# Expert tiles of two 64-slot halves in place of one 128-slot tile

## The chip, the cores and the metric

The kernel runs on one core of one Trainium2 chip. The metric is the time of one execution on the device, in microseconds (us); lower is better.

## The reference

T = 1024 rows (4 x 256) of width H = 256 go through four blocks, each added to the rows under a gate (the tanh of a scalar).

```
x = x + tanh(g_xattn[0]) * attention0(layernorm(x), ctx)     # softmax of a normalised similarity
x = x + tanh(g_ffn[0])   * experts0(layernorm(x))            # 8 experts, width 688, top 2 by a softmax
x = x + tanh(g_xattn[1]) * (0.6 * sigmoid(si + sj + b) + 0.4 * layernorm(x))
x = x + tanh(g_ffn[1])   * (experts1(xn) + shared(xn))       # xn = layernorm(x); 15 experts, width 176, top 2
# an expert: silu(x @ gate.T) * (x @ up.T) @ down.T, times its routing weight; shared: one such for every row
```

All products are in fp32.

## The kernel before, in words

Everything is in one program with an instruction stream written out by hand for each engine: `sync` (loads and stores), `gpsimd` (indirect gathers and scatters), `scalar`, `vector`, `tensor`. Semaphores order them. `mix[0]` is the first expert stage (stage 0: 8 experts), `mix[1]` the second (stage 1: 15 experts and a shared one).

**Routing.** `route` picks two experts for each row. Each expert gets a run of slots, rounded up to whole tiles of P = 128 slots; `ranks` (TensorE) counts rows by expert, `inverse` (TensorE, from one-hots that VectorE makes) finds for each slot its row. The number of tiles is a bound that holds for any input, `most_tiles`: S0 = 23 for stage 0 and S1 = 30 for stage 1. `m.owner` holds the expert of each tile. `split_shares` and `sum_shares` bring the routing weight of each slot of stage 0 into slot order, with 16 more one-hots at L911.

**A tile.** GpSimd gathers its 128 rows into `x_in` (`gather`, L387). TensorE turns them (`turn_x`, L1072: two transposes of 128 x 128 into PSUM), VectorE copies them to `xT` (`copy_xT`, L960). TensorE multiplies by gate and up (`gate_up0`, L1245; `gate_up1`, L1285): the turned rows are the stationary operand, 128 x 128, and the weights move past, in `wgu` at an offset that `owner` gives. In stage 0 it goes by two halves c of the width 688, each with gate and up and two contraction chunks: 8 products with 344 moving columns. In stage 1 it is 2 products with 352. ScalarE takes the tanh (`tanh_half`, L561, L566), VectorE makes the hidden rows in two operations (`hidden`, L940 and L944, L950 and L954), TensorE turns them (`turn_h`, L1216, 6 or 2 transposes), ScalarE and VectorE copy them to `hT` (L572, L931), TensorE multiplies by the down weights in `wdn` (`down`, L1225, 6 or 2 products with 256 moving columns). ScalarE copies the result to `y_sb` (L587, L655) and GpSimd scatters it: adding into `sums` in stage 0 (L395), into `results` in stage 1 (L399).

**Order.** On TensorE, `step0(s)` is `turn_h(s)`, `gate_up0(s+1)`, `turn_x(s+2)`, `down0(s)`. `step1(s)` is `turn_h(s)`, `gate_up_slots(s+2)`, `turn_x(s+3)`, `down(s)`; the last four steps of stage 1 and four ahead of its routing are the shared expert's. On VectorE `step0(s)` is `copy_hT(s)`, the first half of `hidden(s+1)`, `copy_xT(s+2)`, the second half.

**Weights.** All eight experts of stage 0 fit in SBUF: `wgu` and `wdn`. Four are loaded at the start, four once tile 1 has been gathered; `sync` counts them in order in `w0_order` (`mark_expert`, L315), and `gate_up0` waits for its own expert. The weights of stage 1 are loaded over those of stage 0 as these are done with, after `most_tiles(k)` tiles.

Of the kernel before, what the change touches and what calls it, by code (L numbers as in the profile page):

```python
# [14 lines left out]
P = 128  # L15
B, N, H, D = 4, 256, 256, 64
T = B * N
# [3 lines left out]
KH = H // P  # L21
E0, F0 = 8, 688
E1, F1 = 15, 176
SHARED = 0


def most_tiles(experts):

    return min(experts * (T // P), (2 * T + (P - 1) * experts) // P)
# [5 lines left out]
FC0, FC1 = 120, 96  # L35
# [22 lines left out]
C_NH = C_SLOT + S1  # L58
# [25 lines left out]
def build(nc, x, xt, small, vecs, router, const_f, const_h, gu0, wd0, gu1, wd1, out):  # L84
# [16 lines left out]
    with ctx:  # L101
# [3 lines left out]
        def sem(name):  # L105
# [4 lines left out]
        xs = sb("xs", [P, NT, H])  # L110
        xn = sb("xn", [P, NT, H])
        edge = sb("edge", [P, NT, H])
# [13 lines left out]
        keys = edge[:].rearrange("d (b q) n -> d b q n", q=2)  # L126
        xT_all = xn[:].rearrange("p (b k) n -> p b k n", k=KH)
# [34 lines left out]
        xnT = wgu[:, free + 2 * NT * H:free + 3 * NT * H].rearrange("p (i h) -> p i h", h=H)  # L162

# [9 lines left out]
        w0_order = sem("w0_order")  # L173
# [12 lines left out]
        pure_onehots, shares_ready, shares_turned, shares_done = (  # L186
            sem("pure_onehots"), sem("shares_ready"), sem("shares_turned"), sem("shares_done"))
# [10 lines left out]
                   "lt": E1 * E1, "scmp": S1 * (E1 - 1), "place": 2 * NT, "c12": 2 * NT, "rest": 2 * NT, "share": S0, "lo": 2 * NT, "hi": 2 * NT,  # L198
# [27 lines left out]
        class Mixture:  # L226


            def __init__(m, n, experts, tiles, chunks, wide, ahead):
# [26 lines left out]
                m.half = sem(f"half{n}")  # L256
                W, k2 = experts, 2 * NT
                m.oh, m.w12 = work("oh", 2, NT, W), work("w12", 2, NT, W)
                m.L2, m.R2 = (work(x, NT, W) for x in ("L2", "R2"))
                m.top, m.which = work("top", NT, 8), work("which", NT, 8, dt=u32)  # L260
                m.v1, m.v2 = m.top[:, :, 0], m.top[:, :, 1]
                m.A = work("A", NT + 1, W, dt=fp16)
# [6 lines left out]
                m.lt = work("lt", W, W)  # L269
                m.filled, m.tl = work("filled", W, dt=i32), work("tl", W, dt=i32)  # L270
                m.base, m.incl = work("base", W), work("incl", W)
                m.scmp, m.ownf = work("scmp", tiles, W - 1), work("ownf", tiles)
                m.owner = work("owner", tiles, dt=i32)
# [3 lines left out]
        split = xn[:].bitcast(fp16).rearrange("p i h -> p (i h)")[:, 0:2 * NT * 3 * S0].rearrange(  # L277
# [5 lines left out]
        def steps(step, total):  # L283

            for s in range(total):
                step(s, s % RING)

# [172 lines left out]
        def _(act):  # L460
# [114 lines left out]

            m = mix[0]
            tanh_half(m, 0, 0)

            def step0(s, r):
# [4 lines left out]
                if s == 0:  # L584
# [3 lines left out]
                                     scale=share[:, s:s + 1]).then_inc(m.y_copied, 1)  # L588

# [47 lines left out]
            for i in range(NS):  # L637
                copy_hT(m1, i, i % 2)
                if i + 2 < NS:
                    act_on_shared(i + 2)  # L640
                copy_z(i, i)
                if i == 1:
                    route_exps(m1)
            tanh_half(m1, NS, 0)
            tanh_half(m1, NS + 1, 1)

            def step1(s, r):
# [3 lines left out]
                if s < m1.S:  # L651
# [3 lines left out]
                    nc.scalar.activation(y_sb[:, r, :], psum[7][:, 0:H], ACT.Copy).then_inc(m1.y_copied, 1)  # L655
                else:
# [6 lines left out]
        def _(dve):  # L663
# [140 lines left out]
            def route(m):  # L804
# [3 lines left out]
                slots = cf[:, C_SLOT:C_SLOT + S1]  # L808
# [35 lines left out]
                else:  # L844
# [4 lines left out]
                then(nc.vector.tensor_scalar(m.filled, m.ranks[:, NT, :], float(P - 1), None, ALU.add))  # L849
                then(nc.vector.tensor_scalar(m.tl, m.filled, 7, None, ALU.logical_shift_right))  # L850
# [4 lines left out]
                    out=m.R2, in0=m.base.unsqueeze(1).to_broadcast([P, NT, E]), scalar=float(P),  # L855
# [11 lines left out]
                for i in range(2 * NT):  # L867
# [8 lines left out]
                    m.scmp[0:1], cf[0:1, C_SLOT:C_SLOT + m.S].unsqueeze(2).to_broadcast([1, m.S, E - 1]),  # L876
                    m.incl[0:1, 0:E - 1].unsqueeze(1).to_broadcast([1, m.S, E - 1]), ALU.is_ge))
# [27 lines left out]
            def split_shares(m):  # L905

                c12 = m.c12.rearrange("p k i -> p (k i)")
                for i in range(2 * NT):
                    if i == NT:
                        copy_xT(m, 0, 0)  # L910
                    nc.vector.tensor_scalar(lo1[:, i, :], ch[:, H_LO:H_LO + P], m.lo[:, i:i + 1], None,  # L911
                                            ALU.is_equal).then_inc(pure_onehots, 1)
# [5 lines left out]
                for q in range(3):  # L918
                    nc.vector.tensor_tensor(split[:, :, q], hi1[:, :, 0:S0],
                                            parts[:, q].unsqueeze(2).to_broadcast([P, 2 * NT, S0]),  # L920
                                            ALU.mult).then_inc(shares_ready, 1)

            def sum_shares():
                dve.wait_ge(shares_turned, 1)
                nc.vector.tensor_reduce(out=share, in_=turned.rearrange("p (q s) -> p s q", q=3), axis=X,
                                        op=ALU.add).then_inc(shares_done, 1)
# [34 lines left out]

            m = mix[0]
            split_shares(m)
            hidden(m, 0, 0, m.half)
            sum_shares()
            copy_xT(m, 1, 1)

            def step0(s, r):
# [65 lines left out]

            copy_xT(m1, 0, 0)
            copy_xT(m1, 1, 1)
            dve.wait_ge(m1.h_made, NS)
            hidden(m1, NS, 0, m1.half)
            copy_xT(m1, 2, 0)
            hidden(m1, NS + 1, 1, m1.half)  # L1040

            def step1(s, r):
                if s < m1.S - 3:
                    copy_xT(m1, s + 3, (r + 1) % 2)
                if s < LATE - 2:
                    hidden(m1, s + (NS + 2), r % 2, m1.half)

# [19 lines left out]
        def _(pe):  # L1067
# [133 lines left out]

            def turn_x(m, t, r):
# [3 lines left out]
                for k in range(KH):  # L1206
                    last = turn(psum[6][:, k * P:(k + 1) * P], x_in[:, r, k * P:(k + 1) * P])
                last.then_inc(m.xT_done, 1)

            def turn_h(m, s, r):  # L1210
# [3 lines left out]
                for j in range(m.chunks):  # L1214
                    bank, col = (4, j * P) if j < 4 else (5, (j - 4) * P)
                    last = nc.tensor.transpose(psum[bank][0:m.wide, col:col + P],  # L1216
# [205 lines left out]
```

## Time and profile before

| | |
|---|---|
| median of 3 runs | 398.61 us (396.7 to 400.75) |
| the profiled execution | 396.49 us |
| its span, first to last instruction | 394.5 us |
| mean granted clock of TensorE, share of full | 0.905 |
| TensorE matmul busy, share of the span | 88% |

Engines: PE is TensorE's matmul, PEld its weights load, which overlaps it; DVE is VectorE, ACT ScalarE, POOL GpSimd, SP the queue of loads and stores. L12 is line 12 of the kernel. `MATMUL ... x16` counts passes: an fp32 product of the code is two passes, a transpose one. The profile models the end of a matmul, so durations overlap and the distance between starts is its pace. Times are from the start of the span.

### The profile page before, as it was taken

What the parts mean: (1) busy time and instruction counts of PE and PEld (TensorE: products, weight loads), DVE (VectorE), ACT (ScalarE), POOL (GpSimd) and SP (SyncE); (2) the same over time, 40 slices, a digit from 0 to 9 for tenths busy, and PEclk for the clock granted to TensorE, in tenths of its full rate; (3) what the DMA queues carried; (4) which work ended last, traced back from release to release, by engine and by line L of the source; (5) the groups of instructions that cost most, each with busy time, mean ns of one, the idle gap of its engine ahead of it and who ended that gap; (6) DMA issues with size and microseconds to landing.
All of it is one profiled execution on the core that took longest, in us unless ns stands there. A gap on an engine that the chain in (4) does not pass through costs nothing.

```text
span 394.5 us, 5334 instructions
## 1 busy us (share of the span) xinstructions
PE 346.3 (88%) x1544; PEld 255.9 (65%) x1544; DVE 178.3 (45%) x590; ACT 121.1 (31%) x310; POOL 137.2 (35%) x138
## 2 busy tenths in 40 slices
PE   8966599999999999999999999039849999999991
PEld 6635556777777777777777777028625777777760
DVE  2678884323333234233333231883753444333337
ACT  1555101222223222222223222563512333333341
POOL 0012051224323323242221313230662777777320
PEclk9995579999999999999999999555866999999996
DMA  7999849981322621213537931411011333344136
GB/s 246 332 293 284 260 148 324 296 246 34 42 40 38 194 34 27 40 29 40 180 82 227 282 75 13 120 53 56 0 53 40 108 99 103 98 104 106 55 127 232
DMA packets 22384, 50.89 MB, mean 129 GB/s; under 512 B 2920, under 2 KB 12392, under 8 KB 21336
## 3 DMA queue, kind: packets, MB, share of 16 engines
q1 hardware_dynamic: 14680, 35.78, 28.8%
q0 software_dynamic: 7296, 13.90, 16.0%
q10 hardware_dynamic: 384, 0.89, 0.7%
q8 instruction: 15, 0.25, 0.3%
q14 instruction: 9, 0.07, 0.1%
HBM read 39.29 MB, written 11.27 MB: 128 GB/s over the span
## 4 chain that ended last, share of the span: by engine, by line
PE 79%; DVE 10%; DMA 6%; ACT 2%; issue 2%; POOL 1%; DVEq 0%; POOLq 0%; SPq 0%
PE bank L1245 27%; PE bank L1225 22%; PE bank L1285 12%; PE bank L1216 5%; PE bank L1072 5%; PE bank L1132 2%; PE bank L1080 2%; DMA sums<-y_sb,route_dst 2%; DVE st L684 2%; DMA x_in<-rows,route_tok 2%; DMA wgu<-results 1%; DVE z L762 1%; DVE xs L982 1%; PE bank L1152 1%; POOL fs L375 1%
## 5 line engine op out<-in xcount | busy, mean ns | idle before, releaser
L1245 PE MATMUL bank<-wgu,xT 128*128 x368 | 110.4, 453 | 0.8 <-DVE xT L960 0.7
L1225 PE MATMUL bank<-wdn,hT 120*128 (+2 forms) x428 | 104.3, 383 | 3.9 <-ACT hT L572 3.9
L1245 PEld LDWEIGHTS bank<-wgu,xT 128*128 128x128 f32 x368 | 68.1, 190 | 33.3 <-issue 1.4
L1225 PEld LDWEIGHTS bank<-wdn,hT 120*128 120x128 f32 (+1 forms) x428 | 76.7, 190 | 16.2 <-issue 4.4
L387 POOL DMA_INDIRECT x_in<-rows,route_tok x53 | 52.0, 981 | 83.5 <-PE bank L1072 62.6
L395 POOL DMA_INDIRECT sums<-y_sb,route_dst x23 | 36.4, 1581 | 79.5 <-ACT y_sb L587 47.5
L960 DVE COPY xT<-bank 128x256 f32<-128x256 f32 x53 | 22.5, 424 | 69.7 <-PE bank L1072 69.7
L561 ACT ACTIVATE th<-bank 128x344 f32<-128x344 f32 x46 | 21.0, 457 | 95.5 <-PE bank L1245 95.5
L940 DVE SCALAR_TENSOR_TENSOR hh<-th,bank 128x344 f32<-128x344 f32 x46 | 23.4, 508 | 54.9 <-ACT th L561 54.9
L1285 PE MATMUL bank<-wgu,xT 128*128 x120 | 43.8, 490 | 1.5 <-DVE xT L960 1.5
L399 POOL DMA_INDIRECT results<-y_sb,route_dst x30 | 29.6, 986 | 16.5 <-ACT y_sb L655 9.5
L572 ACT ACTIVATE hT<-bank 96x256 f32<-96x256 f32 (+1 forms) x61 | 27.8, 456 | 6.6 <-PE bank L1216 6.6
L931 DVE TENSOR_SCALAR hT<-bank 120x256 f32<-120x256 f32 x23 | 9.8, 425 | 41.2 <-PE bank L1216 41.2
L1285 PEld LDWEIGHTS bank<-wgu,xT 128*128 128x128 f32 x120 | 21.7, 202 | 9.9 <-issue 4.2
L587 ACT ACTIVATE y_sb<-bank,route_share 128x256 f32<-128x256 f32 x23 | 10.9, 474 | 54.7 <-PE bank L1225 51.6
L1072 PEld LDWEIGHTS bank<-cf,x_in 128*128 128x128 f32 x106 | 15.3, 147 | 18.6 <-issue 6.3
L566 ACT ACTIVATE th<-bank 128x176 f32<-128x176 f32 x38 | 12.1, 318 | 43.6 <-PE bank L1285 43.6
L1072 PE MATMUL bank<-cf,x_in 128*128 128x128 f32 x106 | 21.3, 284 | 4.1 <-DMA x_in<-rows,route_tok 4.1
L944 DVE TENSOR_TENSOR hh<-hh,bank 128x344 f32<-128x344 f32 x46 | 23.6, 512 | 1.6
L1216 PE MATMUL bank<-cf,hh 128*120 128x128 f32 x138 | 18.9, 272 | 0.9 <-DVE hh L944 0.9
L655 ACT ACTIVATE y_sb<-bank 128x256 f32<-128x256 f32 x30 | 11.5, 384 | 24.1 <-PE bank L1225 24.1
L1216 PEld LDWEIGHTS bank<-cf,hh 128*120 128x120 f32 x138 | 16.3, 137 | 3.3 <-DVE hh L944 1.0
(145 smaller groups left out, 332.5 us busy)
## 6 DMA issues: line engine op xcount, KB each, us to landing
wgu<-gu SPq DMA_DIRECT2D x8, 1376.0 KB, 18.9
wdn<-wd SPq DMA_DIRECT2D x8, 720.0 KB, 23.4
wgu<-gu SPq DMA_DIRECT2D x3, 1408.0 KB, 6.5
wdn<-wd SPq DMA_DIRECT2D x5, 576.0 KB, 8.1
rows<-xn SPq DMA_DIRECT2D x8, 256.0 KB, 4.4
wgu<-results SPq DMA_DIRECT2D x4, 512.0 KB, 5.2
wgu<-gu SPq DMA_DIRECT2D x1, 1056.0 KB, 5.5
xn<-xt SPq DMA_DIRECT2D x4, 256.0 KB, 7.4
```

Of the source, the lines that this page charges most:

```text
L387: nc.gpsimd.indirect_dma_start(out=x_in[:, t % RING, :], out_offset=None, in_=rows, in_offset=bass.IndirectOffsetOnAxis(ap=m.tok[:, t:t + ...
L395: nc.gpsimd.indirect_dma_start(out=sums, out_offset=bass.IndirectOffsetOnAxis(ap=m.dst[:, s:s + 1], axis=0), in_=y_sb[:, s % RING, :], in_ ...
L399: nc.gpsimd.indirect_dma_start(out=results, out_offset=bass.IndirectOffsetOnAxis(ap=m.dst[:, s:s + 1], axis=0), in_=y_sb[:, s % RING, :], ...
L572: nc.scalar.activation(hT[0:m.wide, 0:n], psum[4][0:m.wide, 0:n], ACT.Copy, scale=0.5 / UNITS if m.n == 0 else 0.5).then_inc(m.hT_copied_a, 1)
L940: nc.vector.scalar_tensor_tensor(out=hh[:, cols], in0=th[:, cols], scalar=1.0, in1=psum[2 * c][:, 0:CH0], op0=ALU.add, op1=ALU.mult).then_ ...
L944: nc.vector.tensor_tensor(hh[:, cols], hh[:, cols], psum[2 * c + 1][:, 0:CH0], ALU.mult).then_inc(m.h_made, 1)
L960: nc.vector.tensor_copy(xT[:, r, :], psum[6][:, 0:H]).then_inc(m.xT_copied, 1)
L1072: return nc.tensor.transpose(dst, src, cf[:, C_ID:C_ID + P])
L1216: last = nc.tensor.transpose(psum[bank][0:m.wide, col:col + P], rows[:, j * m.wide:(j + 1) * m.wide], cf[:, C_ID:C_ID + P])
L1225: last = mm(psum[7][:, 0:H], hT[0:m.wide, j * P:(j + 1) * P], wd(j), start=(j == 0), stop=(j == m.chunks - 1))
L1245: last = mm(psum[2 * c + g][:, 0:CH0], xT[:, r, k * P:(k + 1) * P], wgu[:, bass.ds(at + (k * 4 + 2 * c + g) * CH0, CH0)], start=(k == 0), ...
L1285: last = mm(psum[r][:, 0:2 * F1], src[:, k * P:(k + 1) * P], wgu[:, bass.ds(at + k * 2 * F1, 2 * F1)], start=(k == 0), stop=(k == KH - 1))
```

## The change

A tile of 128 slots becomes two halves of 64 slots, each with one expert of its own (HALF = 64). Runs of slots are rounded up to 64, and `most_tiles` is half the bound on halves, rounded up. Each product of an expert tile becomes two: the first 64 columns of the stationary operand with the weights of the first half's expert, into the PSUM partitions 0 to 63, and the last 64 columns with the second half's, into partitions 64 to 127. The first half's weights are read in place at an offset out of a register. The second half's are copied beforehand to a fixed place: VectorE copies the gate and up weights (`stage_gate_up0`, four copies of 128 x 688 a tile, `stage_gate_up1`, one of 128 x 704), ScalarE the down weights (`stage_down0`, one of 120 x 1536 a tile, `stage_down1`, one of 128 x 512). In stage 0 there is one such place, in stage 1 there are two in turn. Both engines and TensorE read the owner's index into registers.

In stage 1 the transposes of `turn_x` and `turn_h` become products with the identity, in halves as well (`turn_rows`); in stage 0 they stay. The shared expert's products are made in halves with the same weights. FC1 goes from 96 to 128. `copy_xT` moves behind the second half of `hidden` in VectorE's `step0`. Waits for the weights of tiles from 5 on are for all eight experts. The 16 one-hots of L911 go: the shares are made from the weighted ones and divided by their value (`m.pad`). The three row buffers become one, `rows3`, in which the fixed places of stage 0 lie.

```diff
+def most_halves(experts):
+    return min(experts * (T // HALF), (2 * T + (HALF - 1) * experts) // HALF)
 def most_tiles(experts):
-    return min(experts * (T // P), (2 * T + (P - 1) * experts) // P)
+    return -(-most_halves(experts) // 2)
-FC0, FC1 = 120, 96
+FC0, FC1 = 120, P
...
+        def weights_of(eng, expert, t):
+            if t <= RING:
+                eng.wait_ge(w0_order, expert + 1)
+            else:
+                eng.wait_ge(w0_order, E0)
...
+            def stage_down0(t):
+                expert = second_owner(mix[0], t)
+                weights_of(act, expert, t)
+                nc.scalar.activation(stage_dn0[0:FC0, :], wdn[0:FC0, bass.ds(expert * WD0, WD0)],
+                                     ACT.Copy).then_inc(mix[0].dn_staged, 1)
...
                 nc.scalar.activation(y_sb[:, r, :], psum[7][:, 0:H], ACT.Copy,
                                      scale=share[:, s:s + 1]).then_inc(m.y_copied, 1)
+                if s < m.S - 1:
+                    stage_down0(s + 1)
...
-                for i in range(2 * NT):
-                    if i == NT:
-                        copy_xT(m, 0, 0)
-                    nc.vector.tensor_scalar(lo1[:, i, :], ch[:, H_LO:H_LO + P], m.lo[:, i:i + 1], None,
-                                            ALU.is_equal).then_inc(pure_onehots, 1)
...
+            def stage_gate_up0(t, expert, c):
+                half = slice(2 * c * CH0, 2 * (c + 1) * CH0)
+                kept_gu = stage_gu0.rearrange("p (k f) -> p k f", k=KH)[:, :, half]
+                for k in range(KH):
+                    nc.vector.tensor_copy(kept_gu[:, k, :], wgu[:, bass.ds(expert * GU0 + (k * 4 + 2 * c) * CH0, 2 * CH0)]
+                                          ).then_inc(mix[0].gu_staged, 1)
...
             def step0(s, r):
                 copy_hT(m, s, r)
+                if s < m.S - 2:
+                    expert = second_owner(m, s + 2)
+                    weights_of(dve, expert, s + 2)
                 if s < m.S - 1:
                     hidden(m, s + 1, r, m.half, (0,))
                 if s < m.S - 2:
-                    copy_xT(m, s + 2, r % 2)
+                    stage_gate_up0(s + 2, expert, 0)
                 if s < m.S - 1:
                     hidden(m, s + 1, r, m.half, (1,))
+                if s < m.S - 2:
+                    copy_xT(m, s + 2, r % 2)
+                    stage_gate_up0(s + 2, expert, 1)
...
             dve.wait_ge(m1.experts_ready, 1)
...
+            stage_gate_up1(0)
+            stage_gate_up1(1)
             copy_xT(m1, 0, 0)
...
+            def turn_rows(dst, src):
+                for part in (FIRST, SECOND):
+                    last = mm(dst[part, :], src[:, part], ident, start=True, stop=True)
+                return last
...
                 for j in range(m.chunks):
-                    last = mm(psum[7][:, 0:H], hT[0:m.wide, j * P:(j + 1) * P], wd(j),
-                              start=(j == 0), stop=(j == m.chunks - 1))
+                    for part, wd in ((FIRST, first), (SECOND, second)):
+                        last = mm(psum[7][part, 0:H], hT[0:m.wide, j * P:(j + 1) * P][:, part], wd(j),
+                                  start=(j == 0), stop=(j == m.chunks - 1))
...
                 for c in range(2):
+                    if t == 0 and c == 1:
+                        pe.wait_ge(first_staged, KH)
+                    else:
+                        pe.wait_ge(m.gu_staged, KH * (2 * t + c + (t == 0)))
                     for g in range(2):
                         for k in range(KH):
-                            last = mm(psum[2 * c + g][:, 0:CH0], xT[:, r, k * P:(k + 1) * P],
-                                      wgu[:, bass.ds(at + (k * 4 + 2 * c + g) * CH0, CH0)],
-                                      start=(k == 0), stop=(k == KH - 1))
+                            col = (k * 4 + 2 * c + g) * CH0
+                            for part, w in ((FIRST, wgu[:, bass.ds(at + col, CH0)]), (SECOND, stage_gu0[:, col:col + CH0])):
+                                last = mm(psum[2 * c + g][part, 0:CH0], xT[:, r, k * P:(k + 1) * P][:, part], w,
+                                          start=(k == 0), stop=(k == KH - 1))
```

## Rows read from the trace of the kernel before

**Rows 1.** The page: span, TensorE's busy time, granted clock in 40 slices, in tenths.

```profile
span 394.5 us, 5334 instructions
PE 346.3 (88%) x1544; PEld 255.9 (65%) x1544; DVE 178.3 (45%) x590; ACT 121.1 (31%) x310; POOL 137.2 (35%) x138
...
PEclk9995579999999999999999999555866999999996
```

**Rows 2.** Chain that ended last, stage 0: start us, us, what.

```profile
134.42 0.66 PE bank L1216 x6
135.08 4.63 PE bank L1245 x16
139.71 0.22 PE bank L1072 x2
139.93 2.59 PE bank L1225 x12
```

**Rows 3.** The same chain in stage 1.

```profile
342.77 0.22 PE bank L1216 x2
342.99 1.19 PE bank L1285 x4
344.17 0.22 PE bank L1072 x2
344.39 0.94 PE bank L1225 x4
```

**Rows 4.** Timeline of GpSimd in stage 1: start, us, instruction, idle before it.

```profile
343.06 0.97 POOL L387 DMA_INDIRECT x_in<-rows,route_tok  x1 [0.30 <-issue]
344.33 0.99 POOL L399 DMA_INDIRECT results<-y_sb,route_dst  x1 [0.30 <-issue]
```

**Rows 5.** Groups by line and shape: busy us, mean ns of one.

```profile
L1225 PE MATMUL bank<-wdn,hT 120*128 x276 | 63.5, 379 | 0.8 <-ACT hT L572 0.8
```

**Rows 6.** L1295's instructions: duration ns min/median/max, first and last start.

```profile
L1295 PE MATMUL bank<-small_sb x16: 168/250/250, 243.6 to 245.2; 65*128 65x1 f32 x16
```

**Rows 7.** Groups by line and shape, VectorE and ScalarE.

```profile
L944 DVE TENSOR_TENSOR hh<-hh,bank 128x344 f32<-128x344 f32 x46 | 23.6, 512 | 1.6
L960 DVE COPY xT<-bank 128x256 f32<-128x256 f32 x53 | 22.5, 424 | 69.7 <-PE bank L1072 69.7
L561 ACT ACTIVATE th<-bank 128x344 f32<-128x344 f32 x46 | 21.0, 457 | 95.5 <-PE bank L1245 95.5
L572 ACT ACTIVATE hT<-bank 120x512 f32<-120x512 f32 x23 | 13.7, 598 | 6.0 <-PE bank L1216 6.0
L954 DVE TENSOR_TENSOR kv<-kv,bank 128x176 f32<-128x176 f32 x34 | 11.5, 337 | 1.2
```

**Rows 8.** Timeline of one step of stage 0.

```profile
134.46 0.47 ACT L587 ACTIVATE y_sb<-bank,route_share 128x256 f32<-128x256 f32 x1 [2.35 <-PE bank L1225]
...
137.43 0.46 ACT L561 ACTIVATE th<-bank 128x344 f32<-128x344 f32 x1 [1.72 <-PE bank L1245]
...
138.47 0.51 DVE L944 TENSOR_TENSOR hh<-hh,bank 128x344 f32<-128x344 f32 x1
...
140.31 0.50 DVE L940 SCALAR_TENSOR_TENSOR hh<-th,bank 128x344 f32<-128x344 f32 x1
140.84 0.51 DVE L944 TENSOR_TENSOR hh<-hh,bank 128x344 f32<-128x344 f32 x1
...
142.36 0.82 PE L1216 MATMUL bank<-cf,hh 128*120 128x128 f32 x6
```

**Rows 9.** Start of stage 0 on VectorE, and the marks of the weights.

```profile
52.02 1.39 DVE L911 TENSOR_SCALAR z<-ch,lower 128x128 f16<-128x128 f16 x8
...
L315 SPq EVENT_SEMAPHORE  x8: 17/17/17, 43.9 to 91.5; - x8
```

**Rows 10.** TensorE on the way into stage 1: timeline, and the chain.

```profile
273.06 5.04 PE L1285 MATMUL bank<-wgu 128*128 128x352 f32 x8
...
296.72 0.44 PE bank L1072 x2
```

More of the change, by code:

```diff
@@ L807, in route @@
                 lt = cf[:, C_LT:C_LT + E1 * E1].rearrange("p (a b) -> p a b", a=E1)[:, 0:E, 0:E]
-                slots = cf[:, C_SLOT:C_SLOT + S1]
+                slots = cf[:, C_SLOT:C_SLOT + 2 * S1]
                 def wide(v):
@@ L1215, in turn_h, with down @@
                     bank, col = (4, j * P) if j < 4 else (5, (j - 4) * P)
-                    last = nc.tensor.transpose(psum[bank][0:m.wide, col:col + P],
-                                               rows[:, j * m.wide:(j + 1) * m.wide], cf[:, C_ID:C_ID + P])
+                    if m.n == 0:
+                        last = nc.tensor.transpose(psum[bank][0:m.wide, col:col + P],
+                                                   rows[:, j * m.wide:(j + 1) * m.wide], cf[:, C_ID:C_ID + P])
+                    else:
+                        last = turn_rows(psum[bank][:, col:col + P], rows[:, j * P:(j + 1) * P])
                 last.then_inc(m.hT_done, 1)
-            def down(m, s, wd):
+            def down(m, s, first, second):
                 pe.wait_ge(m.hT_copied_a, s + 1)
@@ L1280, in _, with gate_up1, gate_up_shared, weights @@
             m1 = mix[1]
-            def gate_up1(r, src, at):
+            def gate_up1(r, src, first, second):
                 for k in range(KH):
-                    last = mm(psum[r][:, 0:2 * F1], src[:, k * P:(k + 1) * P],
-                              wgu[:, bass.ds(at + k * 2 * F1, 2 * F1)], start=(k == 0), stop=(k == KH - 1))
+                    for part, w in ((FIRST, first), (SECOND, second)):
+                        last = mm(psum[r][part, 0:2 * F1], src[:, k * P:(k + 1) * P][:, part], w(k),
+                                  start=(k == 0), stop=(k == KH - 1))
                 last.then_inc(m1.gu_done, 1)
-            def gate_up_slots(t, r, expert):
-                at = expert * GU1 + GU1
+            def gate_up_shared(r, src):
+                def weights(k):
+                    return wgu[:, k * 2 * F1:(k + 1) * 2 * F1]
+                gate_up1(r, src, weights, weights)
+            def gate_up_slots(t, r):
+                at = owner(m1, t) * GU1 + GU1
                 pe.wait_ge(m1.xT_copied, t + 1)
-                gate_up1(r, xT[:, r, :], at)
+                pe.wait_ge(m1.gu_staged, t + 1)
+                gate_up1(r, xT[:, r, :], lambda k: wgu[:, bass.ds(at + k * 2 * F1, 2 * F1)],
+                         lambda k: stage_gu1[:, t % 2, k * 2 * F1:(k + 1) * 2 * F1])
             for i in range(NT):
```

139 lines of the change are left out of this document (101 added, 38 removed).

## The prediction

> **What bounds the kernel now.** I first read the page's busy shares and its line of granted clock: TensorE (PE) is busy for 88% of the span, and the clock is at its full level (2.4 GHz) over both expert stages, with a cold stretch at the half level between them [rows 1]. Busy matmul time alone says little, as matmuls overlap, so next comes the chain of waits in order of time. Inside stage 0 it never leaves TensorE: a step is 6 turns of the hidden rows (0.66 us), 16 gate and up passes (4.63), 2 turns of x (0.22) and 12 down passes (2.59), 8.10 us together, and the next step follows without a gap [rows 2]. A 344-column pass takes 4.63 / 16 = 0.289 us, a 256-column pass 2.59 / 12 = 0.216 us, a turn 0.11 us. An fp32 product in the code is two passes, 8 products and 16 passes per tile; a turn is one. 23 such steps are 186 us, nearly half of the time. The stage 1 step on the same chain is 0.22 + 1.19 + 0.22 + 0.94 = 2.57 us [rows 3]; four down passes at 0.216 are only 0.87, so TensorE's own work is 2.50. GpSimd's gather and scatter take 0.97 + 0.30 + 0.99 + 0.30 = 2.56 us a step, with no wait but its own issue [rows 4]: GpSimd and TensorE bound stage 1 together. 30 steps are 77.1 us.
>
> **What the change removes.** The tile count is worked out from the bound on padding. Whole tiles: (2048 + 127 x 8) / 128 = 23 and (2048 + 127 x 15) / 128 = 30. Halves: (2048 + 63 x 8) / 64 = 39, so 20 tiles, and (2048 + 63 x 15) / 64 = 46, so 23 tiles. Three stage 0 steps go (24.3 us) and seven stage 1 steps (18.0 us), together 42.3 us at most, if a step keeps its length. The gathers and scatters of ten tiles go with them; GpSimd stays at 2.56 us a tile and drops out as a bound if the TensorE step grows beyond that.
>
> **What a step becomes in stage 0.** Each product turns into a product of 64 columns for the first half and one for the second, with the same moving length. No row of before shows two products side by side. The bounds: fully side by side, the 32 passes of gate and up take the place of 16; one after the other, they take 32 x 0.289 = 9.26 us. I take side by side, because the two write different partitions and hold different columns of the array. The Trainium skill's page TensorE: Matmul & The Clock Gate, Part 3, states a measured 2.38x for three column tiles run concurrently; no row here shows it.
>
> A product's two passes share their half, so the order is first-high, first-low, second-high, second-low: first-low can run beside second-high, and second-low beside the next first-high. Per unbroken run one slot is lost, 0.289 + 0.216 = 0.505 us a step.
>
> Turns in stage 0 stay 128 wide, so a step changes four times between whole array and halves. Before, changing from turn to product costs nothing: 8.10 is exactly the sum of its passes [rows 2]. If the array has to empty first, the cost is the tail of a matmul, 0.379 (mean duration [rows 5]) - 0.216 (pace) = 0.163 us, and at worst a bare weights load on top: the 16 one-column passes of L1295 start between 243.6 and 245.2, one every 1.6 / 15 = 0.106 us [rows 6]. So 0 to 0.27 us per change; a gain is excluded, since nothing is shortened. I take the middle, 0.13, as the two nearest rows say 0 and 0.16. Four changes are 0.52 us. The Trainium skill's TensorEngine Tiling (Array Packing), Key Properties, states the rule that speaks against this change: switching the tiling mode drains the engine. With a whole drain at the 0.163 us tail instead of my 0.13, the sum would be 20 x 4 x 0.033 = 2.6 us longer. No row here shows a switch.
>
> A step is then 8.10 + 0.505 + 0.52 = 9.12 us; 20 of them are 182.5 against 186.3: **-3.8 us**.
>
> **The copies, and what hides them.** VectorE adds four copies of 128 x 688 a tile. From 337 ns at 176 columns and 512 at 344 the slope is 1.04 ns a column [rows 7], so one copy is 0.87 us and four 3.5 us. If copies between SBUF tiles run at twice that rate it is under 2 us; no row shows a plain one. VectorE now does 2.9 us in 8.10 (two copies of 256 columns at 0.42, four hidden products at 0.51 [rows 7]). The last hidden product of a tile ends at 141.35, 1.0 us before the next turn at 142.36 [rows 8]. The first pair of copies goes between the two halves of the hidden product, an ideal 1.74 us into the gap of 1.33 from 138.98 to 140.31, so it delays the second half by 0.4 us out of 1.0 of slack; copy_xT, now behind it, ends some 1.5 us into the longer step's last 2.5. The second pair ends before its 2.3 us deadline in the next step. Cost 0; were the slack gone, each 0.1 us would be 2 us in all. ScalarE adds one copy of 1536 columns: 0.598 + 1024 x 0.83 = 1.45 us, the slope from 457 ns at 344 and 598 at 512 [rows 7], behind the result copy, which ends at 134.93 in [rows 8]. Queued behind it are copy_hT (0.6), whose readers, the down passes, come only after gate and up, and the next tanh, which starts at 137.43: 134.93 + 1.45 + 0.6 = 137.0, so both fit. Cost 0. Loads of an expert index into a register on both engines lie in waits for TensorE; 0 to 0.3 us each, hidden.
>
> From tile 5 on VectorE waits for all eight experts. The last mark of the weights is at 91.5 us [rows 9]; step 3 of the new kernel needs it at 62 + 3 x 9.1 + 2.5 = 92. Cost 0 to 0.5, taken 0.
>
> **The start of stage 0.** Gate and up wait for xT(0). Ahead of xT(0), eight one-hots leave VectorE (1.39 us [rows 9]) and two copies (1.74) and a maximum (0.2) enter: about +0.5 us. The other eight one-hots pay for the two copies ahead of the second hidden half. **+0.5 us**.
>
> **Stage 1.** Here every turn becomes a product with the identity in halves: 8 passes of 128 moving columns in place of 2 turns. Side by side that is 4 x 0.11 = 0.44 us instead of 0.22; one by one it is 0.87. It is also 8 weights loads of 64 columns, between half of 0.106 and 0.106 each. I take 0.50, near the lower end, since 128-column loads already hide behind longer passes. There is no mode change inside a step. Step: 0.50 + 1.19 + 0.50 + 0.87 = 3.06 us, above GpSimd's 2.56, so the joint bound becomes TensorE alone. 23 x 3.06 = 70.4 against 77.1: **-6.7 us**; the ends are 2.94 and 3.8 a step. VectorE adds 704 columns, 0.51 + 360 x 1.04 / 1000 = 0.89, and does 2.0 us in 3.06; ScalarE adds 0.6 and does 1.7. The four shared tiles at the end turn in halves too, 4 x 0.28 = **+1.1 us**.
>
> The way into stage 1 runs at the half clock: eight gate and up passes of the shared tiles in 5.04 us [rows 10], with the ranks queued behind them on TensorE and VectorE waiting for those. The lost slot (0.59) and a change (0.16) push the ranks back: +0.75. The two copies ahead of xT(0), 1.8 us, fall mostly into the gather's flight: +0.2. Then come turns at half clock, 0.44 a pair [rows 10], growing by 0.6 three times, and gate and up passes with a lost slot of 0.59 twice: +3.0. Sum **+3.9 us**, end points 2 and 6.
>
> **Sum.** -3.8 + 0.5 - 6.7 + 1.1 + 3.9 = -5.0 us. The profiled execution took 396.49 us, of which 394.5 are span; it becomes 391.5. The median of the runs shown is 398.61, 2.1 above, so I forecast 393.6, rounded to **394 us**. Much of the 42 us goes into lost slots, switches, slower turns and the cold entry.
>
> **Rivals.**
> (a) Switching costs nothing, as today between turn and product. Then 20 x 0.52 = 10.4 us come back: 383; with the turns at 0.44 as well, 380. For it: the gapless chain of [rows 2]. Against: a matmul's tail exists.
> (b) The slower side: the switch costs the tail and a bare load, 0.27 us. From 0.18 us per change the stage 0 step passes 9.3 and that stage is a loss. At 0.27 it is +11 us on my sum, 405; with stage 1 turns at 0.7 each, 23 x 0.4 = 9 us more, 414.
> (c) Weights loads aren't hidden in halves. In [rows 2] they are: 16 passes at 0.289 leave no room for 0.106 each. If 64-column loads stood bare at 0.053 behind each of a step's 56 passes in halves, that is up to 3.0 us a stage 0 step and 1.7 a stage 1 step, 60 + 39 us: near 490; half of it hidden, 443. The Trainium skill's TensorE: Matmul & The Clock Gate, Part 3, has a rule of this kind: loads overlap running matmuls only when the row group differs, and two column halves share theirs. In the whole array the trace already contradicts it, so it gets a small chance.
> (d) The change doesn't do what it says: the halves run one after the other. Stage 0: 9.26 + 5.18 + 0.88 = 15.3 us a step, 306 against 186; stage 1: 1.74 + 2.38 + 1.73 = 5.9 a step, 135 against 77. Near 575 us.
>
> **How the numbers follow.** Mine 0.38 (388 to 401), (a) 0.27 (379 to 388), (b) 0.17 (401 to 414), (c) 0.07, (d) 0.11. The range reaches from 379 to 412 and leaves out (c), (d) and the end of (b), 2 in 10. Within 1% of 398.6 (394.6 to 402.6) is about what a measurement can't tell from no change. Faster by over 1%: all of (a) and half of mine, 0.45. Within: 0.21. Slower: (b), most of it, (c), (d), 0.34.
>
> **What would show it.** Side by side: pairs of matmuls of the two halves starting together, and 32 gate and up passes in about 4.9 us. Switch: the time from the last turn to the first half product, and back, beyond the pace; four changes make the step 9.1. Stage 1: a step near 3.06 with GpSimd waiting for ScalarE. Copies: VectorE busy some 6.3 us a stage 0 step at 0.87 a copy, with no wait of TensorE on them; a wait of gate and up for the copies would prove me wrong, as would a stage 0 step below 8.7 or above 9.5.

## The result and the profile after

| | before | after |
|---|---|---|
| median | 396.71 us (395.86 to 400.75, 10 runs) | 378.95 us (377.23 to 381.17, 10 runs) |
| ratio | | 0.9538, 95% interval 0.9506 to 0.9569 |

The change makes the kernel 17.8 us faster. The forecast of 394 stood 4.6 below the 398.61 of the first three executions, which is 1.9 above the median of all ten. It is missed, and the time lies just under the range's lower end of 379. The profiled execution of the changed kernel is a late one, 384.45 us with a span of 382.6: a store of rows took 6.64 us of the queue's time and 8.44 us to land, so that the first gather began at 55.07 instead of 50.12. The chain of waits at that place:

```profile
37.60 6.64 SPq L338
...
45.77 8.44 DMA rows<-rows
```

The steps are read from this profile all the same. Where stretches of the whole run are added up, I use the profile of the same kernel run again (`again`, median 379.23, span 379.4), which hasn't this delay.

**Stage 0.** The chain of waits of the changed kernel, one step, as in [rows 2]; x32 counts the passes of both halves.

```profile
138.08 0.80 PE bank L1323 x6
138.88 4.78 PE bank L1361 x32
143.66 0.37 PE bank L1167 x2
144.03 2.74 PE bank L1335 x24
```

Sum 8.69 us, where 8.10 stood and 9.12 was forecast. Each of the four stretches is longer than its counterpart by the same 0.14 to 0.15: 0.66 to 0.80, 4.63 to 4.78, 0.22 to 0.37, 2.59 to 2.74. Each begins with a change between whole array and halves. Beyond that the 32 passes of two halves take no more time than 16 did. TensorE's timeline shows why:

```profile
138.81 0.50 PE L1361 MATMUL bank<-wgu,xT 128*64 x1
138.82 0.50 PE L1361 MATMUL bank<-rows,xT 128*64 128x344 f32 x1
139.15 0.45 PE L1361 MATMUL bank<-wgu,xT 128*64 x1
139.16 0.45 PE L1361 MATMUL bank<-rows,xT 128*64 128x344 f32 x1
```

The weights `wgu` are the first half's, read in place; `rows` is the fixed place of the second half's. The passes start in pairs 10 ns apart, and the next pair 0.29 to 0.34 us later (4.78 / 16 = 0.30 on the mean). A product's two passes (high, low) run beside the two of the other half, one for one.

**Stage 1.** The same chain, as in [rows 3]:

```profile
345.22 1.18 PE bank L1401 x8
346.40 0.44 PE bank L1302 x8
346.84 0.87 PE bank L1335 x8
347.71 0.44 PE bank L1302 x8
```

2.93 us, forecast 3.06. A turn as eight passes of products takes 0.44, four pairs of 0.11. GpSimd, which kept pace with TensorE in [rows 4], now waits for ScalarE 22 times:

```profile
L416 POOL DMA_INDIRECT results<-y_sb,route_dst x23 | 28.0, 1216 | 17.5 <-ACT y_sb L706 17.2 <-issue 0.3
```

**The copies.** Groups by line and shape (busy us, mean ns of one), and VectorE's timeline of one stage 0 step:

```profile
L1021 DVE COPY rows<-wgu 128x688 f32 x78 | 36.9, 514 | 3.7 <-issue 3.7
L601 ACT ACTIVATE rows<-wdn 120x1536 f32 x20 | 29.6, 1482 | 3.7 <-issue 3.7
L1027 DVE COPY wgu<-wgu 128x704 f32 x23 | 12.2, 529 | 10.1 <-issue 10.1
```

```profile
142.93 0.94 DVE L1021 COPY rows<-wgu 128x688 f32 x2
144.19 0.51 DVE L990 SCALAR_TENSOR_TENSOR hh<-th,bank 128x344 f32<-128x344 f32 x1 [0.33 <-ACT th L578]
144.74 0.51 DVE L994 TENSOR_TENSOR hh<-hh,bank 128x344 f32<-128x344 f32 x1
...
145.50 0.94 DVE L1021 COPY rows<-wgu 128x688 f32 x2
```

Two copies take 0.94 us, not 1.74. VectorE still waits for the tanh after the first pair, and the last hidden product ends at 145.25, 1.5 us before the next turn at 146.77. ScalarE's copy was sized right: 1.48 for a forecast 1.45.

**Where the time went, by stretches of TensorE's chain** (starts read from the chains of before and of `again`):

| stretch | before | again | difference | forecast |
|---|---|---|---|---|
| start, to gate and up of tile 1 | 61.95 | 65.85 | +3.9 | +0.5 |
| from there to the first load behind the last scatter of stage 0 | 186.46 | 174.52 | -11.9 | -3.8 |
| to the first shared gate and up | 24.81 | 25.01 | +0.2 | 0 |
| to gate and up of tile 0 of stage 1 (routing) | 20.79 | 22.39 | +1.6 | +0.95 |
| from there to the end of the span | 100.49 | 91.63 | -8.9 | -2.6 |
| span | 394.5 | 379.4 | -15.1 | -5.0 |

The forecast of the last two rows splits the entry's +3.9 into 0.75 + 0.2 ahead of gate and up and 3.0 behind it, and adds -6.7 and +1.1 to the latter.

The +3.9 of the first row is mostly the clock of this one execution. The stretches 56 to 58 and 58 to 60 us of `again` and then of another kernel below (`beside`), whose code is the same up to there (columns: length, busy us and instructions of PE, PEld, DVE, ACT, POOL, granted clock, DMA share, GB/s):

```profile
56.00:58.00 2.00, 2.00 (x10) 0.97 (x8) 1.26 (x4) 0.00 (x0) 0.68 (x1) 0.50 0.80 297
58.00:60.00 2.00, 2.00 (x8) 0.73 (x6) 0.00 (x0) 0.00 (x0) 0.00 (x0) 0.50 0.98 401
```

```profile
56.00:58.00 2.00, 2.00 (x18) 1.01 (x16) 1.16 (x4) 0.14 (x1) 0.57 (x1) 1.00 0.87 330
58.00:60.00 2.00, 2.00 (x16) 0.82 (x12) 1.55 (x4) 0.31 (x1) 0.00 (x0) 1.00 0.95 380
```

`again` goes through most of gate and up of tile 0 at half clock (1.2 GHz), `beside` at the full one (2.4 GHz), and reaches tile 1 at 62.81, 0.9 behind before. That 0.9 is the start's own price. (The chain of `again` names a transfer of weights, landed at 65.75, as what released tile 1. TensorE's turns ahead of it end at 65.71, so the transfer costs at most 0.04 us.)

### The profile page after: what moved, and what is told of

Same layout as the page of the kernel before. It is cut to its first block, busy times and chain, and to the rows that moved or that the text cites. A ratio compares the mean times of both kernels' runs of the same rounds, so it can differ in the third digit from the quotient of the medians.

```text
span 382.6 us, 7592 instructions
## 1 busy us (share of the span) xinstructions
PE 326.7 (85%) x2484; PEld 199.3 (52%) x2484; DVE 207.3 (54%) x639; ACT 152.6 (40%) x322; POOL 122.2 (32%) x118
## 4 chain that ended last, share of the span: by engine, by line
PE 70%; DVE 9%; DMA 9%; ACT 3%; issue 3%; SPq 2%; POOL 2%; DVEq 0%; POOLq 0%; ACTq 0%
PE bank L1361 24%; PE bank L1335 19%; PE bank L1401 9%; PE bank L1302 5%; PE bank L1323 4%; DMA sums<-y_sb,route_dst 3%; PE bank L1167 3%; DMA rows<-rows 2%; PE bank L1175 2%; DMA wgu<-results 2%; DVE st L737 2%; SPq L338 2%; PE bank L1227 2%; DVE z L815 1%; DMA x_in<-rows,route_tok 1%
## 5 line engine op out<-in xcount | busy, mean ns | idle before, releaser
L1361 PE MATMUL bank<-wgu,xT 128*64 x320 | 99.0, 463 | 1.0 <-DVE xT L1010 0.9
L1361 PE MATMUL bank<-rows,xT 128*64 128x344 f32 x320 | 99.0, 463 | 0.0
L1335 PE MATMUL bank<-wdn,hT 120*64 (+2 forms) x396 | 88.4, 383 | 5.3 <-ACT hT L589 5.2
L1361 PEld LDWEIGHTS bank<-wgu,xT 128*64 128x64 f32 x320 | 42.9, 139 | 46.7 <-issue 7.2
L1335 PEld LDWEIGHTS bank<-wdn,hT 120*64 120x64 f32 (+1 forms) x396 | 46.7, 136 | 31.3 <-issue 10.0
L1335 PE MATMUL bank<-rows,hT 120*64 120x256 f32 x240 | 56.0, 383 | 0.0
L1361 PEld LDWEIGHTS bank<-rows,xT 128*64 128x64 f32 x320 | 42.9, 139 | 0.0
L1021 DVE COPY rows<-wgu 128x688 f32 x78 | 36.9, 514 | 3.7 <-issue 3.7
L1401 PE MATMUL bank<-wgu,xT 128*64 (+1 forms) x184 | 33.0, 480 | 2.4 <-DVE xT L1010 2.4
L1335 PEld LDWEIGHTS bank<-rows,hT 120*64 120x64 f32 x240 | 31.3, 137 | 0.0
```

The costliest lines, as they stand in the source:

```text
L1021: nc.vector.tensor_copy(kept_gu[:, k, :], wgu[:, bass.ds(expert * GU0 + (k * 4 + 2 * c) * CH0, 2 * CH0)]).then_inc(mix[0].gu_staged, 1)
L1335: last = mm(psum[7][part, 0:H], hT[0:m.wide, j * P:(j + 1) * P][:, part], wd(j), start=(j == 0), stop=(j == m.chunks - 1))
L1361: last = mm(psum[2 * c + g][part, 0:CH0], xT[:, r, k * P:(k + 1) * P][:, part], w, start=(k == 0), stop=(k == KH - 1))
L1401: last = mm(psum[r][part, 0:2 * F1], src[:, k * P:(k + 1) * P][:, part], w(k), start=(k == 0), stop=(k == KH - 1))
```

## The experiments

Each is timed beside the kernel before, which had medians of 396.5 to 396.8. Differences are from `again` where nothing else is said.

**The same kernel again.**

> The changed kernel as it is, for a profile in which the routing and the stores ahead of stage 0 are undisturbed, and as the base of the runs beside it. Both theories: 379 us, ratio 0.954; a stage 0 step of 8.69 us, a stage 1 step of 2.93. The theory that the gain came from the steps alone expects the start of the first gate and up product at 54 to 55 us, as before; the rival, that part of it comes from a faster start, expects it earlier than 53.

Measured: 379.23 us (378.37 to 381.18, 5 runs), ratio 0.9549 [0.9523, 0.9575]. In its profile gate and up of tile 0 begin at 55.38 us (54.47 before), so no part of the gain comes from a faster start. One kernel's median is good to about 1 us.

**Are the halves' passes bound to each other in the order?** (two executions)

```diff
-                    for g in range(2):
+                    for second_half in range(2):
+                      for g in range(2):
...
-                            for part, w in ((FIRST, wgu[:, bass.ds(at + col, CH0)]), (SECOND, stage_gu0[:, col:col + CH0])):
+                            for part, w in (((SECOND, stage_gu0[:, col:col + CH0]),) if second_half else
+                                            ((FIRST, wgu[:, bass.ds(at + col, CH0)]),)):
```

> Gate and up of stage 0 with the four first-half products of each half c ahead of the four second-half ones, all else the same. Theory (only neighbours in the instruction stream run side by side, since a half takes one product after the other and issue is in order): the 32 passes take nearly 9.2 us in place of 4.78, less one product's overlap in each half c (2 x 0.58), so 8.1 a tile, +3.3 us x 20 = 66, near 445 us. Rival (TensorE looks ahead far enough to pair products that lie four apart): no change, 379.

Measured: 405.98 us, ratio 1.0226 [1.0186, 1.0265]; 1.34 us a tile more. Neither theory's number came out. The chain, and TensorE's timeline:

```profile
135.74 6.10 PE bank L1363 x32
```

```profile
135.67 1.66 PE L1363 MATMUL bank<-wgu,xT 128*64 x5
136.88 0.50 PE L1363 MATMUL bank<-rows,xT 128*64 128x344 f32 x1
137.16 0.45 PE L1363 MATMUL bank<-wgu,xT 128*64 x1
...
140.22 1.61 PE L1363 MATMUL bank<-rows,xT 128*64 128x344 f32 x5
```

The second half's first pass starts at 136.88, ahead of three first-half passes (137.16, 137.45, 137.74) that stand before it in the program. It starts when the first half's third product does. From there the two run side by side; at the end five passes of the second half are grouped, four of them behind the last of the first half. 6.10 is 1.32 more than the 4.78 of the changed kernel: four passes of lag are 4 x 0.289 = 1.16, and the other 0.16 isn't placed. So each half is a stream of its own, and a product waits only for its own half, but it must first be reached: with four products of one half in a row, the first of the other is reached two products late.

**The same in runs of two.**

```diff
-                        for k in range(KH):
+                        for second_half in range(2):
+                          for k in range(KH):
...
-                            for part, w in ((FIRST, wgu[:, bass.ds(at + col, CH0)]), (SECOND, stage_gu0[:, col:col + CH0])):
+                            for part, w in (((SECOND, stage_gu0[:, col:col + CH0]),) if second_half else
+                                            ((FIRST, wgu[:, bass.ds(at + col, CH0)]),)):
```

> Within each of the four banks of a stage 0 tile, the first half's two products come ahead of the second half's two, where the changed kernel alternates after each product. Theory (each half has a stream of its own, and TensorE gets ahead by about two products, as when four of a kind stood together and the first pass of the second half came four passes later): the second half's first product starts within the first product's passes or just behind, the streams catch up bank by bank, gate and up take 4.8 to 5.4 us in place of 4.78: 379 to 391, most likely 379 to 382. Rival (a half's products run beside the other's only when they stand next to each other in the order): four passes of each bank alone, 8 slots of 0.289 more, 7.1 us: about 425.

Measured: 381.16 us (380.46 to 382.43), ratio 0.9598 [0.9542, 0.9653]. The chain, and the timeline:

```profile
132.85 4.83 PE bank L1363 x32
```

```profile
135.14 0.45 PE L1363 MATMUL bank<-wgu,xT 128*64 x1
135.20 0.45 PE L1363 MATMUL bank<-rows,xT 128*64 128x344 f32 x1
```

4.83 against 4.78: the halves run 0.06 us apart instead of 0.01, and the pairs still form. With two in a row nothing is lost, with four in a row 1.3 us. The theory of two products in hand fits both runs; that neighbours in the order are needed does not.

**What a change of mode costs.** (The mode is whole array or halves.) `inside` puts a spare whole-array transpose between the two halves c of gate and up, in 18 steps; `beside` puts the same transpose beside the turn of x, where the mode is the whole array already. Their difference is two changes a step and nothing else.

```diff
+                    if t > 1 and c == 1:
+                        nc.tensor.transpose(psum[6][:, 3 * P:4 * P], ident, cf[:, C_ID:C_ID + P])
```

```diff
+                if m.n == 0 and t > 1:
+                    nc.tensor.transpose(psum[6][:, 3 * P:4 * P], ident, cf[:, C_ID:C_ID + P])
```

> The same spare transpose, but between the two halves c of gate and up, so that it adds two changes between halves and the whole array in each of 18 steps. Theory (a change costs 0.15 us, the tail of a matmul): 18 x (0.11 + 0.30) = 7.4 us, 386, 5.4 over the run with the transpose beside turn_x. Rival (a change costs nothing and the 0.15 us at each border is something else, such as a wait): 2.0 us, 381, equal to the other run. My second rival, tail and bare weights load at 0.27: 11.7 us, 391.

> One spare transpose of 128 x 128 more in each of 18 stage 0 steps, beside the two of turn_x, where the array is whole anyway. It adds no change of mode: 18 x 0.11 = 2.0 us, 381.

Measured: `inside` 388.15 us, ratio 0.977 [0.9732, 0.9807]; `beside` 382.18, ratio 0.9639 [0.9605, 0.9674]. The difference is 6.0 us, 6.0 / 36 = 0.166 us a change; with each median good to about 1 us that is no closer than 0.13 to 0.20. The chain of `inside`:

```profile
138.23 2.46 PE bank L1363 x16
140.69 0.26 PE bank L1354
140.95 2.46 PE bank L1363 x16
```

2.46 + 0.26 + 2.46 = 5.18 where one run takes 4.78; less the transpose's own 0.11 that is 0.29 for two changes, 0.15 each. The rival of free changes falls. The Trainium skill's TensorEngine Tiling (Array Packing), Key Properties, says that a change of tiling mode drains the engine; the trace agrees in that each change costs 0.15 us at full clock. What that time is made of stays open. It is about the matmul's tail of 0.163, but also about one load of 64 columns (0.139, the mean of L1361's loads): at a change of `again` the first load is recorded at 148.80 and its matmul at 148.81, where `x_in_halves`, with no change at that place, has the load at 137.71 and its matmul at 137.99. The two added together, 0.27 and more, it isn't.

**The reverse: stage 1's turns as transposes again.**

```diff
-                    if m.n == 0:
+                    if True:
```

(in `turn_x` and in `turn_h`)

> Stage 1 turns its rows and its hidden values as whole-array transposes again, so that a step of stage 1 has four mode changes where the changed kernel has none. Theory (0.15 to 0.17 us for each): a step of 0.22 + 0.22 + 1.19 + 0.87 + 4 x 0.15 = 3.10 in place of 2.93, 23 steps, about 4 us more: 383 (382 to 384.5). Rival (changes free, a half's product dearer than a transpose): 2.50, 10 us less: 369.

Measured: 383.93 us (381.78 to 388.59), ratio 0.9664 [0.9611, 0.9717], 4.7 above `again`. The chain:

```profile
323.33 0.37 PE bank L1167 x2
323.70 1.01 PE bank L1335 x8
324.72 0.37 PE bank L1323 x2
325.09 1.33 PE bank L1401 x8
```

3.08 us, forecast 3.10. Every stretch carries its 0.14 to 0.15. Turning by products costs twice the passes' time (0.44 for 0.22) and is still cheaper here, since two turns cost 0.44 more and four changes would cost 0.59.

**The same trade in stage 0**, for the turn of x.

```diff
-                    if m.n == 0:
+                    if False:
```

> Stage 0 turns the gathered rows as products with the identity in two column halves, as stage 1 does, in place of whole-array transposes. A step then keeps two of its four mode changes. Theory (a mode change costs 0.15 to 0.17 us, the halves' passes pair): the turn's stretch goes from 0.37 to some 0.44 plus nothing at its border with down, the last product of gate and up also loses its border: step 8.69 -> about 8.61, 20 steps, 1.6 us less: 377.5, between 376.5 and 379. Rival (the price lies in the transposes themselves or in the weight loads at these borders, not in the change of mode): the turn costs twice the instructions with the same borders, about 0.22 a step more: 383.5. Rival (mode changes are free): 0.07 a step more, 380.5.

Measured: 379.00 us (378.42 to 380.92), ratio 0.9582 [0.9525, 0.9639]. The chain of waits:

```profile
133.38 4.78 PE bank L1361 x32
138.16 0.44 PE bank L1302 x8
138.60 2.59 PE bank L1335 x24
```

With the 0.80 of the hidden turns that is 8.61 a step, as worked out, but the median isn't lower. From gate and up of tile 1 to the last down product of the stage it is 165.4 us, and 166.8 in `again`: 1.45 saved. In this execution that last product then took 4.52 us, at a granted clock of 0.72 from 229 to 235 us, and gave it back. `both` (below), with the same edit, has the same 165.4, then 2.83 us at a clock of 1.00 over the same time, so the 4.52 doesn't go with the edit. The step and the stretch are shown, the gain in the median is not.

**The copies, taken away and doubled.** `one_column` copies one column only from the second tile (stage 0) or the third (stage 1) on, on both engines, and leaves out the rest of each copy; `twice_copied` makes every VectorE copy of stage 0 twice.

```diff
-                nc.vector.tensor_copy(stage_gu1[:, t % 2, :], wgu[:, bass.ds(expert * GU1 + GU1, GU1)]
+                w = GU1 if t < 2 else 1
+                nc.vector.tensor_copy(stage_gu1[:, t % 2, 0:w], wgu[:, bass.ds(expert * GU1 + GU1, w)]
```

(and so for the other three copies)

```diff
+                    then(nc.vector.tensor_copy(kept_gu[:, k, :], wgu[:, bass.ds(expert * GU0 + (k * 4 + 2 * c) * CH0, 2 * CH0)]))
```

> The copies of the second half's weights to their fixed places are made in full for the first tile (stage 0) or the first two (stage 1) only, and of one column from then on, on both engines: the second halves of later tiles use weights of an earlier tile, so that part of the result is left out. Theory (the copies lie beside TensorE's work, whole): same time as the changed kernel, 379 (within 1 us). Rival (copies hold TensorE or the transfers of weights back at places, by occupying VectorE and ScalarE ahead of gate and up): up to 20 x 0.5 + 23 x 0.3, faster by 3 to 15 us: 364 to 376.

> Each copy of a second half's gate and up weights in stage 0 (four a tile, 0.5 us each) is made twice by VectorE, 2.1 us more of its time for each tile. Theory (VectorE has slack of some 2 to 4 us a step of 8.7): 379 to 381. Rival (VectorE is within 1 us of setting the step): a step grows by 1 us or more, 20 us over the stage: 395 or above.

Measured: `one_column` 377.73 us (375.61 to 378.13), ratio 0.9494 [0.9437, 0.955]; `twice_copied` 382.15 (381.6 to 382.86), ratio 0.9618 [0.9568, 0.9669]. `one_column` is 1.5 us below `again`, a little outside the 1 us of its forecast, and `twice_copied` 2.9 above it, where 2 at most was forecast. Without the copies stage 0 takes 174.1 us in the table's stretch, with them 174.5, with them doubled 174.7; the steps of `one_column` are 8.69 and 2.93 us, as in `again`. In 100 to 200 us VectorE's busy share goes from 51% in `again` to 73%, and TensorE stays at 100%. First `again`, then `twice_copied`:

```profile
100.00:200.00 100.00, 100.00 (x738) 53.91 (x738) 50.81 (x113) 39.73 (x59) 28.88 (x22) 1.00 0.25 49
```

```profile
100.00:200.00 100.00, 100.00 (x739) 53.81 (x736) 73.32 (x161) 39.44 (x59) 28.88 (x22) 1.00 0.25 49
```

What the doubling costs shows at the start, where no TensorE work covers a copy: gate and up of tile 0 begin at 56.53 (55.38 in `again`) and those of tile 1 at 67.06 (65.85), 1.2 us later. Both profiles pass this place at half clock. The profiled executions differ by 1.7 us, the medians by 2.9; what lies between 1.2 and 2.9 isn't placed. So the copies are hidden in the steps, and bare at the start and, as the next run shows, on the way into stage 1.

**The way into stage 1.** In `again` gate and up of tile 0 wait for VectorE, where before they waited for the gather (289.41, 3.19 us): two weight copies stand ahead of the copy of xT. `entry` moves the copy of xT up by one, ahead of the second of them.

```diff
-            stage_gate_up1(1)
             copy_xT(m1, 0, 0)
+            stage_gate_up1(1)
```

> VectorE's copy of the first turned rows of stage 1 is put ahead of its two copies of second-half weights for the second tile. Theory: TensorE waits at the entry of stage 1 for that copy, which stands behind two weight copies of 0.5 us each, so it starts some 0.5 to 1.3 us sooner: 378.4 (377.9 to 379). Rival: the entry is set by the transfer of the first rows or by weights, or the second tile's gate and up then wait for the copies moved back: 379.2, no change.

Measured: 377.39 us (377.26 to 378.28), ratio 0.9527 [0.9479, 0.9576]. The chain of `again` and that of `entry`:

```profile
284.10 0.42 DVE route_c L953
...
286.00 0.32 DVE wgu L1027
...
286.76 0.53 DVE wgu L1027
287.29 0.34 DVE xT L1010
...
287.77 2.61 PE bank L1401 x8
```

```profile
282.44 0.42 DVE route_c L953
...
284.34 0.51 DVE wgu L1027
284.85 0.36 DVE xT L1010
...
285.36 2.62 PE bank L1401 x8
```

From the routing's L953 to gate and up it is 3.67 in one, 2.92 in the other: 0.75 us won, inside the 0.5 to 1.3 that was forecast for it. The median is 1.8 lower, more than this explains, and the intervals overlap.

**Both of these edits** (their diffs stand above).

> The two edits that were meant to save time together: stage 0's rows turned as products in halves, and the copy of the first turned rows of stage 1 put first on VectorE. By the theory of mode changes and of the entry: 1.6 + 0.5 less: 377 (376 to 378.5). Rival: neither is on the path, 379.

Measured: 378.73 us (377.06 to 380.18), ratio 0.9549 [0.9487, 0.961], with the shortest profiled span of all, 375.2. That is just above the range given for it, and it isn't told apart from the changed kernel by its time; the best median is that of `entry` alone.

**Thirty tiles in stage 1 kept.**

```diff
-S0, S1 = most_tiles(E0), most_tiles(E1)
+S0, S1 = most_tiles(E0), 30
```

> The changed kernel with 30 tiles in stage 1, as before, the seven added ones empty halves. Each tile costs a step of 2.93 us: 7 x 2.93 = 20.5 us more, 399.7 (398 to 402). With the steps of stage 1 before at 2.57 this tells what halving costs a tile (0.36 x 30 = 11) and what fewer tiles give back. Rival (GpSimd's chain of gather and scatter sets the stage's pace once there are more tiles, or the tiles of stage 1 are hidden behind transfers): over 404, or under 396.

Measured: 400.89 us (398.36 to 403.68), ratio 1.01 [1.0057, 1.0143]; 21.7 above `again`, 3.1 a tile. So in stage 1 halving without fewer tiles is a loss: the kernel is 1% slower than before even with the three tiles that stage 0 saves. For stage 0 no run keeps the 23 tiles. Its steps say the same, 8.69 us against 8.10, so that the gain of this change is the tiles that it saves.

## Why the prediction was wrong

- **The step of stage 0, the cause.** "first-low can run beside second-high, and second-low beside the next first-high. Per unbroken run one slot is lost, 0.289 + 0.216 = 0.505 us a step." The failed step is this lost slot (the place of one pass in TensorE's time): it measures 0, as the 32 passes take 4.78 us, the 4.63 of 16 plus one change of mode. I had laid the four passes in one line, in the order of the instructions. A half has its own stream, and the low pass of the first half has no claim on the second half's. 20 x 0.505 = 10.1 us, more than the forecast was off in stage 0 (8.1).
- **Mode changes.** Forecast 0.13 each between 0 and 0.27; measured 0.15 (0.166 by times). 20 x (0.59 - 0.52) = 1.4 us the other way. -3.8 - 10.1 + 1.4 = -12.5 from steps of 8.69; the table has -11.9, so 0.6 is lost outside the steady steps. The step of 8.69 lies under 8.7, which the prediction itself had named as the sign of being wrong.
- **Stage 1's turns.** Forecast 0.50, measured 0.44: a step of 2.93, 3.0 us over 23 steps. Loads of 64 columns are hidden even behind passes of 0.11 us.
- **The way into stage 1.** Up to gate and up +1.6 for +0.95. The copies ahead of xT didn't fall into the gather's flight: the chain leads through them. Behind it, -8.9 for -2.6. Of the 6.3, 3.0 are the turns of the steady steps; most of the rest is the +3.0 for the cold entry, which was again a lost slot, 0.59 twice, and dear turns. From gate and up of tile 0 to the end of the third gate and up it is 9.55 us before and 8.77 in `again`, 0.8 less and not 3.0 more. At half clock `again` has gate and up in 2.61 us (the chain shown for `entry`), before 2.71, and a turn takes 0.88, which is 0.44 more and not 0.6. The clock also came back one gate and up sooner: the three take 2.71, 2.71 and 2.04 us before, 2.61, 2.21 and 1.41 in `again`. The forecast had no term for that, and why it does so stays open. The chains of `again` and of before:

```profile
290.39 0.88 PE bank L1302 x8
```

```profile
294.01 2.71 PE bank L1285 x4
```

- **Side by side, and the count of tiles:** right. 20 and 23 tiles, 32 passes in the time of 16.
- **The copies:** hidden in the steps as forecast, with a size off (0.47 to 0.51, not 0.87), which left more room.
- **The start:** +0.9 in a run with the clock up, for +0.5. With copies of the true size the sum would have given less than 0. What it lacked are the loads of the expert's index into VectorE's registers, put as hidden behind waits: in the chain of `beside` they take 0.8 us there (L1014, from 52.33 to 53.18), bare. The way into stage 1 has 0.7 us of them (L1014) ahead of its two copies in `again`.
- **The rivals.** (a) gave 380 to 383 and comes nearest to the time, but not by its reason: changes are not free, `inside` shows it. Its step of 8.10 + 0.505 + 0 = 8.60 and the true 8.10 + 0 + 0.59 = 8.69 are near each other by chance: it kept a term that isn't there and left out one that is. (b)'s 0.27, tail and bare load together, isn't there either. (c), loads not hidden, falls inside a run of products in halves: the 64-column loads take 0.14 us each (mean of L1361's in the groups), and TensorE's chain has no gap for them there. The rule of the Trainium skill's TensorE: Matmul & The Clock Gate, Part 3, that only another row group hides a load, isn't borne out here; the measurement decides. (d) falls with the pairs.
- **The range.** Its lower end was that of free changes with the lost slot kept. The lost slot had no bound from below of its own, though no row of before showed it; with 0 to 0.505 for it, the range would have begun near 370 (an estimate: 20 x 0.505 below 379).

## What to carry to other kernels

In these runs, all fp32, two column halves of the array work as two TensorEs of half the width: price a product and its twin as one product, and interleave them at least every two products. Each border between whole array and halves costs 0.15 us at full clock, so turn by products with the identity where this removes more borders than it adds pass time (a border saved against 0.11 us for each doubled pass). A copy, or the load of an index into a register, that lies beside TensorE in the steady step can be bare in the first tile of a stage, and the copy that starts TensorE should stand ahead of those for the tile after.

## What the runs showed of the hardware

- **VectorE's plain fp32 copy between SBUF tiles runs at twice the rate of its operations with a PSUM operand.** One column takes 0.15 us (the groups of `one_column`), 704 take 0.53: 0.54 ns a column, where the slope of the rows with a PSUM operand was 1.04.
- **Such a copy slows GpSimd's scatter if it is under way when the scatter starts.** The sources' view of the scatter (ns min/median/max) of `again` and of `one_column`:

```profile
L416 POOL DMA_INDIRECT results<-y_sb,route_dst x23: 969/1306/1311, 299.0 to 362.8; - x23
```

```profile
L416 POOL DMA_INDIRECT results<-y_sb,route_dst x23: 965/987/1002, 297.5 to 360.1; - x23
```

In `again` a scatter starts at 345.38 beside a copy from 345.30 to 345.83 and takes 1.31; with copies of one column it takes 0.99, as before the change. The delay goes by when the copy ends: in `again` it ends 0.45, 0.36 and 0.05 us behind the start of the scatters at 304.39, 301.56 and 298.98, and they take 1.31, 1.22 and 1.00. At 330.74 the copy starts 0.01 behind the scatter, at 330.75, and it takes 0.99. ScalarE's copy isn't the cause: the scatters at 354.45 and 357.41 run beside it alone and take 0.97. In stage 0 of `twice_copied` a copy ends 0.12 us behind the start of the gather at 124.68 and the next starts at 124.83, and the gather keeps its 0.98. The Trainium skill's SBUF — State Buffer, Summary: rules for kernel authors, says that the building of descriptors by GpSimd is starved while VectorE copies in its doubled modes; the trace agrees for a copy that is already under way, with 0.32 us for one of 0.53. GpSimd waits for ScalarE 17.1 us in all here, so the steps of stage 1 don't grow by it: 2.93 us with these copies and in `one_column`.
- **The clock's rise at the start of stage 0 differs from one execution to the next.** Tile 1 was reached at 62.6 to 62.8 us in three profiles (`beside`, `stage1_30`, `pairs_gu`) and at 65.85 in `again`, with next to the same code to that place. A single profile's span is no measure below 1%.
